# A decoder layer on eight cores: transposed scores of two key groups in two 64-row halves of the array

### Which function is being tuned?

```python
def _L0_xattn_ref(hidden_states, encoder_hidden_states, wq, wk, wv, wo, ln_w):
    ...
    q = jnp.einsum('bqd,hd->bqh', x, wq).reshape(B, Qlen, N_HEADS, HEAD_DIM)
    k = jnp.einsum('bkd,hd->bkh', encoder_hidden_states, wk).reshape(B, Klen, N_KV_HEADS, HEAD_DIM)
    ...
    k = jnp.repeat(k, N_REP, axis=1)
    v = jnp.repeat(v, N_REP, axis=1)
    scores = jnp.einsum('bhqd,bhkd->bhqk', q, k) / np.sqrt(HEAD_DIM).astype(np.float32)
    attn = jax.nn.softmax(scores.astype(jnp.float32), axis=-1).astype(q.dtype)
    out = jnp.einsum('bhqk,bhkd->bhqd', attn, v)
```

### Which lines change?

The two groups of a pair move to rows 0 to 49 and 64 to 113, each with its own two rows for the maxima, and the transposed scores of one group contract over its 50 rows alone; in the last part they contract over all 128. The transposed scores of both pairs are issued back to back, and all other work of a step but the values comes after them. The products for the maxima contract over 128 rows in every batch. The query tiles 128 wide no longer cross from one group into the other (their number stays 6 and a rest). ScalarE makes the high part of the turned attention output and of the turned normalised rows, twice in each batch, where VectorE did. Each row of maxima and each query rest is loaded in two pieces, the maxima rows of a query buffer that is used again are cleared by two more loads, and the third key buffer is filled with ones whole, ahead of its first load.

```diff
@@ -53,16 +53,19 @@
 
 
 
-COLS = 2 * REP * SEQ
-FULL, REST = divmod(COLS, P)
+ROW = 64
+GCOLS = REP * SEQ
+COLS = 2 * GCOLS
+GFULL, GREST = divmod(GCOLS, P)
+FULL, REST = 2 * GFULL, 2 * GREST
 PER_PAIR = FULL * UNITS + 1
 MAXIMA = PAIRS * PER_PAIR
 UR = CTX // UNITS + 1
 R0 = [0, UR, CTX - UR]
 REST_COLS = (2 * UNITS - 1) * REST
-MROW_DMAS = 2 * (PAIRS + 1)
+MROW_DMAS = 2 * 2 * (PAIRS + 1)
 KST_DMAS = 2 * TERMS
-QST_DMAS = 2 * TERMS + TERMS
+QST_DMAS = 2 * 2 * TERMS
 
 
 def triple(nc, out, lhs, rhs, first=True, end=True):
@@ -79,7 +82,7 @@
 
     for group in range(2):
         for r, kind in enumerate((0, 0, 1)):
-            at = STACK * group + HD * r
+            at = ROW * group + HD * r
             src = kparts[kind].rearrange("(h a g d) k -> h g d a k", h=HALVES, a=PAIRS, g=2)
             queue.dma_start(keys[at:at + HD].bitcast(F32), src[part, group]).then_inc(loaded, 16)
 
@@ -88,22 +91,24 @@
 
     for group in range(2):
         for r, kind in enumerate((0, 1, 0)):
-            at = STACK * group + HD * r
+            at = ROW * group + HD * r
             src = qparts[kind, b].rearrange("a (g d i) t -> g d a (i t)", g=2, i=REP)[group]
-            cols = slice(group * REP * SEQ, (group + 1) * REP * SEQ)
-            queue.dma_start(queries[at:at + HD, :, cols].bitcast(F32), src).then_inc(loaded, 16)
-            if group == 1:
-                rest = rest_queries[at:at + HD, :, (UNITS - 1) * REST:UNITS * REST].bitcast(F32)
-                queue.dma_start(rest, src[:, :, REP * SEQ - REST:REP * SEQ]).then_inc(loaded, 16)
+            queue.dma_start(queries[at:at + HD, :, group * GCOLS:(group + 1) * GCOLS].bitcast(F32), src).then_inc(loaded, 16)
+            first = (UNITS - 1) * REST + group * GREST
+            rest = rest_queries[at:at + HD, :, first:first + GREST].bitcast(F32)
+            queue.dma_start(rest, src[:, :, GFULL * P:GCOLS]).then_inc(loaded, 16)
 
 
 def load_maxima_rows(queue, queries, part, high, low, loaded):
 
     for r, (rows, rest) in enumerate((high, low)):
-        to = queries[2 * STACK + r:2 * STACK + r + 1, part * PAIRS:(part + 1) * PAIRS, :].bitcast(F32)
-        for a in range(PAIRS):
-            queue.dma_start(to[:, a, 0:FULL * P], rows[a * FULL:(a + 1) * FULL, :].bitcast(F32)).then_inc(loaded, 16)
-        queue.dma_start(to[:, :, FULL * P:COLS], rest[:, :].bitcast(F32)).then_inc(loaded, 16)
+        for group in range(2):
+            at = ROW * group + STACK + r
+            to = queries[at:at + 1, part * PAIRS:(part + 1) * PAIRS, group * GCOLS:(group + 1) * GCOLS].bitcast(F32)
+            for a in range(PAIRS):
+                first = a * FULL + group * GFULL
+                queue.dma_start(to[:, a, 0:GFULL * P], rows[first:first + GFULL, :].bitcast(F32)).then_inc(loaded, 16)
+            queue.dma_start(to[:, :, GFULL * P:GCOLS], rest[:, group * GREST:(group + 1) * GREST].bitcast(F32)).then_inc(loaded, 16)
 
 
 def maximum(n):
@@ -117,7 +122,8 @@
 def scores_to_reduce(nc, out, queries, rest_queries, keys, tile, unit):
 
     if tile < FULL:
-        return nc.tensor.matmul(out[:, 0:UN[unit]], queries[:, tile * P:(tile + 1) * P], keys[:, U0[unit]:U0[unit] + UN[unit]],
+        at = tile // GFULL * GCOLS + tile % GFULL * P
+        return nc.tensor.matmul(out[:, 0:UN[unit]], queries[:, at:at + P], keys[:, U0[unit]:U0[unit] + UN[unit]],
                                 start=True, stop=True)
 
     for unit in range(UNITS):
@@ -1176,7 +1182,7 @@
 
             h, k = divmod(s, KT)
             now = [("max", n) for n in taken(s)]
-            parts = [now[0:1], now[1:2], now[2:3], now[3:]]
+            parts = [now[0:1], now[1:2], now[2:], []]
             if maxima_of(s):
                 parts[1] = parts[1] + [("turn", maxima_of(s))]
             if k == 1 and h > 0:
@@ -1220,6 +1226,8 @@
 
                     for i in range(PAIRS):
                         sp.wait_ge(st_full[i], KT * (h - SLOTS + 1))
+                elif h > 1:
+                    sp.wait_ge(k_ones[h], 1)
                 load_key_stacks(nc.sync, kst[h % SLOTS], kparts[b], part, kst_in[h % SLOTS])
 
             def load_queries(b):
@@ -1231,6 +1239,12 @@
 
                     for i in range(PAIRS):
                         sp.wait_ge(st_full[i], KT * HALVES * (b - QB + 1))
+                if b >= QB:
+
+                    for group in range(2):
+                        at = ROW * group + STACK
+                        nc.sync.dma_start(qst[b % QB][at:at + 2].bitcast(F32), qst[b % QB][at + 2:at + 4].bitcast(F32)
+                                          ).then_inc(qst_in[b % QB], 16)
                 load_query_stacks(nc.sync, qst[b % QB], qrest[b % QB], qparts, b, qst_in[b % QB])
 
             def load_maxima(h):
@@ -1294,15 +1308,14 @@
                 b, part = divmod(h, HALVES)
                 if n % MAXIMA == 0:
                     if b > 0:
-                        pe.wait_ge(qst_in[b % QB], 16 * QST_DMAS * loads(b, QB))
+                        pe.wait_ge(qst_in[b % QB], 16 * (QST_DMAS * loads(b, QB) + 2 * (b >= QB)))
                     pe.wait_ge(kst_in[h % SLOTS], 16 * KST_DMAS * loads(h, SLOTS))
                 bank = to_bank(("max", n))
                 if n % MAXIMA == 0 and h < SLOTS:
                     pe.wait_ge(k_ones[h], 1)
 
-                rows = slice(0, P if b < QB else 2 * STACK)
                 at = part * PAIRS + pair
-                scores_to_reduce(nc, ps_mx[:, bank, :], qst[b % QB][rows, at, :], qrest[b % QB][rows, at, :], kst[h % SLOTS][rows, pair, :],
+                scores_to_reduce(nc, ps_mx[:, bank, :], qst[b % QB][:, at, :], qrest[b % QB][:, at, :], kst[h % SLOTS][:, pair, :],
                                  tile, unit).then_inc(mx_full, 1)
 
             def features(m):
@@ -1330,8 +1343,9 @@
                 if s > 0:
                     pe.wait_ge(exp_done[pair], s)
                 for group in range(2):
-                    done = nc.tensor.matmul(ps_st[0:KTN[k], pair, group, 0:REP * SEQ], kst[h % SLOTS][:, pair, K0[k]:K0[k] + KTN[k]],
-                                            qst[h // HALVES % QB][:, h % HALVES * PAIRS + pair, group * REP * SEQ:(group + 1) * REP * SEQ],
+                    rows = slice(ROW * group, ROW * group + STACK + 2) if h < PARTS - 1 else slice(0, P)
+                    done = nc.tensor.matmul(ps_st[0:KTN[k], pair, group, 0:GCOLS], kst[h % SLOTS][rows, pair, K0[k]:K0[k] + KTN[k]],
+                                            qst[h // HALVES % QB][rows, h % HALVES * PAIRS + pair, group * GCOLS:(group + 1) * GCOLS],
                                             start=True, stop=True)
                 done.then_inc(st_full[pair], 1)
 
@@ -1393,11 +1407,8 @@
                 parts = step_work(s) if s < STEPS else [[]] * 4
                 if s < STEPS:
                     scores(s, 0)
-                for kind, at in parts[0] + parts[1]:
-                    fill[kind](at)
-                if s < STEPS:
                     scores(s, 1)
-                for kind, at in parts[2]:
+                for kind, at in parts[0] + parts[1] + parts[2]:
                     fill[kind](at)
                 if s > 0:
                     values(s - 1)
@@ -1413,6 +1424,23 @@
                 if h > 0:
                     act.wait_ge(o_full, h)
                 nc.scalar.copy(oT[:, :], ps_pv[:, 0:REP * SEQ]).then_inc(pv_read, 1)
+
+            def turned_high(step, full, high_done, high):
+                kind, b = step
+                act.wait_ge(full, b + 1)
+                nc.scalar.copy(high, ps_mx[:, place[step] % MX, 0:CH * SEQ].rearrange("p (c q) -> p c q", c=CH)).then_inc(high_done, 1)
+
+            def tokens_high(b):
+                if b > 0:
+                    act.wait_ge(proj_full, b)
+                turned_high(("o_turned", b), oT_full, oT_high, oT_h[:, :, :])
+
+            def normed_high(b):
+                if b == 0:
+                    act.wait_ge(q_sent, 2 * 16 * CH)
+                turned_high(("x2_turned", b), x2T_full, x2T_high, x2T_h[:, :, b * SEQ:(b + 1) * SEQ])
+
+            highs = {"o_turned": tokens_high, "x2_turned": normed_high}
 
             for s in range(STEPS):
                 h, k = divmod(s, KT)
@@ -1424,6 +1452,9 @@
                                          ACT.Exp).then_inc(exp_done[pair], 1)
                 if k == 0 and h > 0:
                     read_output(h - 1)
+                for kind, at in step_work(s)[2]:
+                    if kind in ("o_turned", "x2_turned"):
+                        highs[kind](at)
                 for i in range(CH, len(PIECES)):
                     if square_at(i) + 1 == s and i + STAGES < len(PIECES):
 
@@ -1437,6 +1468,9 @@
                         nc.scalar.activation(squares[:, :], stage[:, i % STAGES, :], ACT.Square, accum_out=size[:, i - CH:i - CH + 1]
                                              ).then_inc(squared, 1)
             read_output(PARTS - 1)
+            for kind, at in last:
```

(5 more changed lines are left out.)

### What does the profiler show before the change?

The page is one execution under the profiler, slowest core; times in us unless marked ns, Lnnn a source line. Parts: engine busy times, 40 slices in busy tenths (PEclk is TensorE's granted clock), DMA queues, the critical chain, the costliest instruction groups (busy, mean ns, idle before and its releaser), DMA issues. The chain is left out here.

```text
span 578.4 us, 8698 instructions; the slowest of 8 cores (574.6 to 578.4 us)
## 1 busy us (share of the span) xinstructions
PE 515.4 (89%) x3161; PEld 350.5 (61%) x3161; DVE 335.2 (58%) x596; ACT 289.8 (50%) x467; POOL 146.8 (25%) x178
## 2 busy tenths in 40 slices
PE   4979898798888858999999999999999997599992
PEld 4956676576666536555556555655556433588881
DVE  3752454534576654987787878788777201333345
ACT  4303544344353110567786777758776883232222
POOL 2212867957485318020001000010100000000003
PEclk9989999899898987999999999999999998799997
DMA  8761565675642619937166281926311100341101
GB/s 221 214 191 35 156 178 148 145 153 129 154 128 67 111 49 157 96 101 146 55 103 113 57 144 41 162 58 115 100 55 40 52 1 1 92 142 54 56 1 59
DMA packets 35079, 59.00 MB, mean 102 GB/s; under 512 B 9929, under 2 KB 20874, under 8 KB 35034
## 3 DMA queue, kind: packets, MB, share of 16 engines
q1 hardware_dynamic: 29418, 48.18, 37.5%
q10 hardware_dynamic: 5616, 10.23, 7.0%
HBM read 49.10 MB, written 9.19 MB: 101 GB/s over the span
## 5 line engine op out<-in xcount | busy, mean ns | idle before, releaser
L1423 ACT ACTIVATE c_prob<-c_ps_st 120x800 f32<-120x800 f32 (+1 forms) x192 | 156.6, 838 | 80.3 <-PE c_ps_st L1333 76.3
L1453 DVE TENSOR_REDUCE c_pmax<-c_ps_mx 128x1 f32<-128x480 f32 (+1 forms) x252 | 150.7, 651 | 33.1 <-PE c_ps_mx L120 32.7
L1347 PE MATMUL c_ps_pv<-c_prob,vaug 120*17 120x400 f32 (+1 forms) x768 | 83.2, 505 | 0.4 <-ACT c_prob L1423 0.4
L981 POOL TENSOR_TENSOR e_cx_l<-e_cx_f,e_cx_h 128x480 fp32r<-128x480 f32 (+1 forms) x48 | 60.3, 1267 | 31.8 <-ACT e_cx_h L752 30.7
L1333 PE MATMUL c_ps_st<-c_qst,kst 128*120 128x400 f32 (+1 forms) x144 | 40.8, 375 | 0.2
L1333 PE MATMUL c_ps_st<-qst,kst 128*120 128x400 f32 (+1 forms) x144 | 40.4, 362 | 0.0
L1333 PEld LDWEIGHTS c_ps_st<-c_qst,kst 128*120 128x120 f32 (+1 forms) x144 | 22.5, 182 | 26.5 <-issue 12.6
L120 PE MATMUL c_ps_mx<-kst,c_qst 96*128 96x480 f32 (+3 forms) x108 | 37.5, 399 | 0.2
L1576 POOL CAST gate_h<-c_stage 128x512 fp32r<-128x512 int32 x12 | 7.4, 616 | 119.2 <-DMA c_stage<-gate 119.1
L1333 PEld LDWEIGHTS c_ps_st<-qst,kst 128*120 128x120 f32 (+1 forms) x144 | 24.2, 182 | 18.0 <-issue 15.3
L752 ACT CAST e_cx_h<-e_cx_f 128x480 fp32r<-128x480 f32 (+1 forms) x36 | 21.4, 599 | 26.3 <-PE e_ps_v L634 26.3
(11 more groups left out here) (225 smaller groups left out, 1062.8 us busy)
## 6 DMA issues: line engine op xcount, KB each, us to landing
e_cx_f<-ctxT SPq DMA_DIRECT2D x32, 240.0 KB, 4.0
kst<-kparts_scratch SPq DMA_DIRECT2D x36, 180.5 KB, 6.2
e_cx_f<-ctxT SPq DMA_DIRECT2D x16, 242.0 KB, 3.4
f_stage<-down SPq DMA_DIRECT2D x14, 256.0 KB, 2.7
c_stage<-gate ACTq DMA_DIRECT2D x13, 256.0 KB, 3.6
c_stage<-up ACTq DMA_DIRECT2D x13, 256.0 KB, 2.7
c_stage<-down ACTq DMA_DIRECT2D x13, 256.0 KB, 2.8
e_stage<-wqkv SPq DMA_DIRECT2D x6, 512.0 KB, 6.3
```

Source lines behind the costliest of these rows:

```text
L981: nc.gpsimd.tensor_tensor(cx_l[:, n % CX, 0:w], cx_f[:, n % CF, 0:w], cx_h[:, n % CX, 0:w].bitcast(F32), ALU.subtract).then_inc(cx_split, 1)
L1347: done = nc.tensor.matmul(ps_pv[32 * c:32 * c + VW, 0:REP * SEQ], vaug[0:KTN[k], b, k, GROUPS * part + c, :], prob[0:KTN[k], s % 2, c, :], ...
L1423: nc.scalar.activation(prob[0:KTN[k], s % 2, 2 * pair:2 * pair + 2, :], ps_st[0:KTN[k], pair, :, 0:REP * SEQ], ACT.Exp).then_inc(exp_done[ ...
L1453: nc.vector.reduce_max(out, scores, AX.X).then_inc(mx_read, 1)
```

### How long did it take before?

| | |
|---|---|
| time, median of 3 runs | 580.7 us (580.1 to 581.13) |
| the profiled execution | 580.18 us, span of its slowest core 578.4 us |
| cores' spans | 574.6 to 578.4 us |
| PE busy | 515.4 us, 89% of the span |
| DVE, ACT, POOL busy | 335.2, 289.8, 146.8 us |

### What happened to the run time?

Change in run time: +1.9%.

The changed kernel takes 590.74 us (median of 4 runs, 588.65 to 595.41) against 580.4 us: ratio 1.0187, 95% interval 1.0125 to 1.025, or 10.9 us. The profiled execution took 589.94 us. Where a kernel had runs in which one die was slowed at a lower clock, times and ratios are those of its other runs.

A forecast was written before the change was run, and what follows sets the result against it. The prediction took TensorE to bound the cross-attention: 30 us saved by overlapping halves, less 13 for shape changes and 2.5 for bunching, about 14.5 us less, giving 566 us, between 553 and 577.

The forecast's parts named there:

- the two halves of the array at once: Cross-attention transposed scores: half-array products of a pair overlap nearly fully, saving 0.36 us a step, 30 us over 84 steps.
- the bunched order: Cross-attention steps with four products for the maxima: putting all ahead of the values, on three banks, costs 2 or 3 us.
- nothing for the loads: Small row loads for the cross-attention: though doubled, they start five steps ahead and stay hidden, at no cost.
- VectorE's mean load: Cross-attention, 260 to 410 us: 174 score reductions keep VectorE busy 110 of 150 us, so it mostly waits for TensorE.
- one more change of the array's shape in each step: TensorE in each cross-attention step: entering and leaving the extra shape costs 0.15 us, 13 us in all.
- the row of the self-attention that the prediction leaned on: Self-attention profile row: 16 products of 200 columns on 32 rows in 0.95 us, taken to show two row bands run at once.
- ScalarE's casts: Eight casts move from VectorE to ScalarE; neither engine is full, so worth about nothing.
- The prediction's way to the other side: Cross-attention: 64-row shape's edges cost more than 0.36 us, bunched products stall TensorE before the values; 588 us; slower 0.12.

### Why was the prediction wrong?

The forecast was 566 us, about 14.5 us faster; the kernel became 10.9 us slower. Its sum had three terms: the two halves of the array at once as a saving of 17 us net, 2 to 3 us as the price of the bunched order, and nothing for the loads. The first was near, the other two were not. (A core goes through 8 parts of 12 steps; each part's scores need the rows of its maxima, which SyncE loads.)

*The main cause is the number of small loads: the step that failed is that they stay hidden.* With the two groups of a pair in two row ranges, each row of maxima is loaded in two pieces, 12 loads a part instead of 6. The prediction said that they start five steps ahead and stay hidden. But SyncE issues them one behind the other, at 0.59 to 0.7 us each for 0.1 or 1.5 KB, so a part's rows take 8.1 us to issue, where six take 4.1. In one part of the changed kernel TensorE was ready for its first scores at 364.88 us, 9.1 us behind the start of the first load, and the last row was there after 11.0. With six loads a part (the low rows of the maxima left out, all else as in the changed kernel) the kernel took 579.03 us against 581.67 us for the kernel before: the six further loads are worth 13.7 us, give or take some 4. About 4 us of that lie at the start of the cross-attention, where nothing covers the first part's rows. The rest are waits at the beginnings of parts, 4.7 to 8.9 us a core, among them 1.98 us at 366.86 us, with TensorE at half its clock (a granted clock of 0.50 from 368 to 370 us) behind it. The prediction counted the lead in steps, and not the issues in microseconds. In the kernel before, the same doubling cost only 5.3 us. Its four steps ahead of the one that waits take 9.88 us together (2.75 + 2.38 + 2.38 + 2.37), those of the changed kernel 8.81 (2.20 + 2.21 + 2.20 + 2.20), so the faster steps themselves appear to uncover the loads; no run changed the lead alone.

*The second cause is the order, which the prediction mis-sized.* It gave 2 to 3 us to bunching the products for the maxima ahead of the values. The kernel before with this order alone was 9.9 us slower (ratio 1.017, interval 1.0126 to 1.0214). In two steps of each part TensorE has four such products and a transpose besides, which all pass through three banks; VectorE needs 0.65 us for each product and has the outputs or the maxima to finish in the same steps. These steps went from 2.81 to 3.75 us. Two things changed for them. The fourth product now stands ahead of the values, where the old order put it behind them; with the fourth alone put back, in the kernel with six loads, the time fell by 2.3 us only. And the second pair's scores no longer stand between the products: with the fourth put back, the third product still came 0.70 us behind the start of the transposes rather than 0.36, because VectorE had not yet emptied the first bank, and the step took 3.01 us. So the larger part of the 9.9 us goes with the second of these; that is read from the timelines, as no run put those scores back alone. VectorE's mean load, 110 of 150 us, hid that these steps wait for it. The Trainium skill says in "TensorEngine Tiling (Array Packing)", section "PSUM Bottleneck", that tiling speeds up TensorE but not the emptying of PSUM; the trace agrees, with 0.651 us for the reduction of a bank before and 0.652 with the halves.

*The halves themselves went as forecast, a little lower.* The prediction had 30 us for the overlap, less 13 us for one more change of the array's shape in each step, 17 us net. With six loads, contracting over all 128 rows instead took 592.64 us against 579.03 us, so the halves save 13.6 us, 0.16 us in each of 84 steps (a plain step 2.20 us against 2.37). Four full products took 0.83 us and four half products 0.56, and the three products for the maxima behind them 0.85 us rather than 0.75. Had the pairs overlapped with no edge, 0.36 us a step would have gone, so 0.20 us stay with the edges of the shape, where the prediction took 0.15. That the overlap is nearly full was not shown by the row of the self-attention that the prediction leaned on: 16 products on 32 rows in 0.95 us, where one after another would take 1.44 (16 x 0.09) and four at a time 0.36. The Trainium skill states in "TensorEngine Tiling (Array Packing)", section "Key Properties", that a change of the tiling mode drains TensorE; the trace agrees as far as these 0.20 us go.

*ScalarE's casts, the clearing loads and the wider key fill show no cost.* For the casts this is as forecast. The kernel with six loads and without the halves (1.0177) and the kernel before with the order alone (1.017) agree within their intervals, which leave room for some 3 us either way.

The prediction's way to the other side gave 588 us, near the measured time, but only half of it came about: the bunched products did stall TensorE, while the edges of the shape cost 0.20 us a step and not more than the 0.36 us that they buy. That its figure came near is luck, since the loads, the largest term, are not in it.

The parts add up: - 13.6 us for the halves, + 9.9 for the order, + 13.7 for the loads, 10.0 us, where the kernel was 10.9 us slower. The first and the last were measured from the same kernel with six loads, so what the sum tests is that the order alone explains the kernel without halves and further loads.

### What carries over to other kernels?

Count small loads by the issuing engine's time for each, not by bytes: at 0.6 to 0.7 us a load here, a change of layout that doubles their number also needs that much more lead, and the lead shrinks when the steps get shorter. Take the load of an engine step by step, not over the stage: where one step carries extra work, an order that sends its products to a small ring of banks in a row, with nothing between them while the banks are emptied, loses more than the mean shows. And when a change joins a gain with its enabling moves, price each move alone; here the gain was real and two moves took it back.

### What did the runs show of the hardware that was not expected?

Row bands of the array do run at the same time for 50-row operands: four products of 400 columns in 0.56 us, the shape's edge among it, against 0.83 us for four full ones. An issue on SyncE of a load between on-chip buffers took 0.59 us for 0.1 KB and, in the kernel before, 0.73 us for 3 KB, so splitting one load in two nearly doubles its price. A wait of 1.98 us in a full stage was followed by a lower clock: TensorE, idle from 364.88 to 366.86 us, had a granted clock of 0.75 from 366 to 368 us, 0.50 from 368 to 370, 0.90 up to 372 and 1.00 behind it.
